# First expert tile loaded from the routing stage, a ring for the routed rows, and Gelu written twice by ScalarE

## What was changed

Three things. First, at the end of routing SyncE waits until the table of tiles is known, loads w1 and the biases of the first tile, waits for all scatters (and for the rows of zeros behind each expert's region), and loads the rows of the first tile; only behind that does it store the slots, and the stage ends when that store has landed. The expert stage keeps these buffers as its first of two and begins with w2 of tile 0. Second, the rows kept for the scatters shrink from eight batches to a ring of four, so that the third and the fourth pair wait for the scatters of the first and the second; each pair has a semaphore of its own. Third, in the last stage ScalarE applies Gelu twice to every piece, once into the f32 tile and once into the fp32r tile, and DVE no longer makes the high part; TensorE waits for both Gelus before it writes the bank again.

```diff
-        h_rows = m.sb("h_rows", [P, B, TT, D])
+        h_rows = m.sb("h_rows", [P, B // 2, TT, D])
...
+        tiles_known = m.sem("tiles_known")
...
-        scattered = m.lasting_sem("scattered")
+        scattered = [m.lasting_sem(f"scattered{i}") for i in range(PAIRS)]
...
                     row = eng.value_load(tail_row[0:1, e:e + 1], min_val=e * REGION, max_val=e * REGION + TOK)
                     eng.dma_start(k["x_slots"][ds(row, SLOTS), :].rearrange("(p j) d -> p (j d)", p=P), zeros[:]
                                   ).then_inc(tails_stored, 16)
+                eng.wait_ge(tiles_known, 1)
+                expert = eng.value_load(k["tile_expert"][0:1, 0:1], min_val=0, max_val=NE - 1)
+                load_w1(eng, w, k["first_w1"], expert).then_inc(k["first_w1_loaded"], 16)
+                load_b1(eng, k, k["first_b1"], expert).then_inc(k["first_bias_loaded"], 16)
+                load_b2(eng, w, k["first_b2"], expert).then_inc(k["first_bias_loaded"], 16)
+                first_row = eng.value_load(k["tile_row"][0:1, 0:1], min_val=0, max_val=N_ROWS - SLOTS)
+                eng.wait_ge(tails_stored, 16 * (NE + 1))
+                for done in scattered:
+                    eng.wait_ge(done, 16 * 2 * T2)
+                load_slots(eng, k, k["first_x"], first_row).then_inc(k["first_x_loaded"], 16)
                 eng.wait_ge(rows_known, 1)
                 eng.dma_start(k["slots"].rearrange("i p n -> p i n"), row_i[:]).then_inc(slots_stored, 16)
                 for h in two:
@@ -602,7 +613,6 @@
                 eng.wait_ge(gaps_stored, 16 * (PAIRS + 1))
                 eng.wait_ge(mask_stored, 16 * (PAIRS + 1))
                 eng.wait_ge(slots_stored, 16)
-                eng.wait_ge(tails_stored, 16 * (NE + 1))
...
                 def rows_out(i, h):
+                    again = isinstance(i, int) and i >= PAIRS // 2
+                    if again:
+                        eng.wait_ge(scattered[i - PAIRS // 2], 16 * 2 * T2)
                     eng.wait_ge(rows_ps, 2 * i + h + 1)
                     for j in two:
-                        last = eng.copy(h_rows[:, ds(2 * i + h, 1), 2 * j:2 * j + 2, :].rearrange("p o t d -> p (o t d)"),
+                        last = eng.copy(h_rows[:, ds(2 * i + h - (B // 2 if again else 0), 1), 2 * j:2 * j + 2, :].rearrange("p o t d -> p (o t d)"),
                                         turn_bank[h][j][:])
                     last.then_inc(rows_sb, 1)
...
                             eng.indirect_dma_start(k["x_slots"], bass.IndirectOffsetOnAxis(slot_i[:, i, t, j:j + 1], 0),
-                                                   h_rows[:, 2 * i + t // TT, t % TT, :], None).then_inc(scattered, 16)
+                                                   h_rows[:, (2 * i + t // TT) % (B // 2), t % TT, :], None).then_inc(scattered[i], 16)
...
-                eng.wait_ge(scattered, 16 * 2 * T2 * PAIRS)
+                for done in scattered:
+                    eng.wait_ge(done, 16 * 2 * T2)
...
                 eng.tensor_copy(k["tile_row"][:], t_row[:])
                 step(eng.tensor_scalar(t_e[:], t_e[:], float(NE - 1), None, ALU.min))
                 step(eng.tensor_copy(k["tile_expert"][:], t_e[:]))
+                eng.sem_inc(tiles_known, 1)
...
-        w1 = [m.sb(f"w1{h}", [P, DC, FF]) for h in two]
+        w1 = [k["first_w1"], m.sb("w1", [P, DC, FF])]
...
-        x = [m.sb(f"x{h}", [P, SJ, D]) for h in two]
+        x = [k["first_x"], m.sb("x", [P, SJ, D])]
...
+                def bring_x(n, h):
+                    load_slots(eng, k, x[h], first_row(n)).then_inc(x_loaded[h], 16)
+
+                def bring_w1(n, h):
+                    load_w1(eng, w, w1[h], expert(n)).then_inc(w1_loaded[h], 16)
+
+                def bring_w2(n, h):
+                    load_w2(eng, w, w2[h], expert(n)).then_inc(w2_loaded[h], 16)
+
+                def bring_bias(n, h):
+                    e = expert(n)
+                    load_b1(eng, k, b1[h], e).then_inc(bias_loaded[h], 16)
+                    load_b2(eng, w, b2[h], e).then_inc(bias_loaded[h], 16)
+
+                bring_w2(0, 0)
+                bring_x(1, 1)
+                bring_w1(1, 1)
+                bring_w2(1, 1)
+                bring_bias(1, 1)
 
...
-                        eng.wait_ge(hid_sb, FC * b + f + 1)
+                        eng.wait_ge(hid_high, FC * b + f + 1)
...
-                        eng.activation(hid[:, f, :], up_bank[f % 2][:], ACT.Gelu_apprx_sigmoid, bias=k["b1"][:, f:f + 1]
-                                       ).then_inc(hid_sb, 1)
+                        for dst in (hid, hid_hi):
+                            last = eng.activation(dst[:, f, :], up_bank[f % 2][:], ACT.Gelu_apprx_sigmoid, bias=k["b1"][:, f:f + 1])
+                        last.then_inc(hid_high, 1)
...
-                        eng.wait_ge(hid_sb, FC * b + f + 3)
-                        eng.tensor_copy(hid_hi[:, f, :], hid[:, f, :]).then_inc(hid_high, 1)
-                        eng.wait_ge(hid_high, FC * b + f + 1)
+                        eng.wait_ge(hid_high, FC * b + f + 3)
                         eng.tensor_tensor(hid_lo[:, f, :], hid[:, f, :], hid_hi[:, f, :].bitcast(F32), ALU.subtract
                                           ).then_inc(hid_split, 1)
...
+def moe_ahead(nc, ctx, k):
+
+    m = Mem(nc, ctx, "moe_ahead", k)
+    for name, shape in (("w1", [P, DC, FF]), ("b1", [P, FC]), ("b2", [P, D]), ("x", [P, SLOTS // P, D])):
+        k["first_" + name] = m.sb(name, shape)
+    for name in ("w1", "bias", "x"):
+        k[f"first_{name}_loaded"] = m.lasting_sem(f"{name}_loaded")
+
+
+def load_w1(eng, w, dst, expert):
+    return eng.dma_start(dst[:], w["L1_cond_exp_w1"][ds(expert, 1)].rearrange("o (c p) f -> p (o c) f", p=P))
+
+
+def load_w2(eng, w, dst, expert):
+    return eng.dma_start(dst[:], w["L1_cond_exp_w2"][ds(expert, 1)].rearrange("o (f p) d -> p (o f) d", p=P))
+
+
+def load_b1(eng, k, dst, expert):
+    return eng.dma_start(dst[:], k["b1_cols"][ds(expert, 1)].rearrange("o p f -> (o p) f"))
+
+
+def load_b2(eng, w, dst, expert):
+    return eng.dma_start(dst[:], w["L1_cond_exp_b2"][ds(expert, 1), :].to_broadcast([P, D]))
+
+
+def load_slots(eng, k, dst, row):
+    return eng.dma_start(dst[:], k["x_slots"][ds(row, SLOTS), :].rearrange("(p j) d -> p j d", j=SLOTS // P))
+
+
...
+            moe_ahead(nc, first_sems, k)
```

More of the change, by code:

```diff
@@ L1062, in stage_moe @@
         two = range(2)
-        w1 = [m.sb(f"w1{h}", [P, DC, FF]) for h in two]
+        w1 = [k["first_w1"], m.sb("w1", [P, DC, FF])]
         w2 = [m.sb(f"w2{h}", [P, FC, D]) for h in two]
-        b1 = [m.sb(f"b1{h}", [P, FC]) for h in two]
-        b2 = [m.sb(f"b2{h}", [P, D]) for h in two]
+        b1 = [k["first_b1"], m.sb("b1", [P, FC])]
+        b2 = [k["first_b2"], m.sb("b2", [P, D])]
         w1_hi, w1_lo = ([m.sb(f"w1_{part}{h}", [P, DC, FF], F32R) for h in two] for part in ("hi", "lo"))
         w2_hi, w2_lo = ([m.sb(f"w2_{part}{h}", [P, FC, D], F32R) for h in two] for part in ("hi", "lo"))
-        x = [m.sb(f"x{h}", [P, SJ, D]) for h in two]
+        x = [k["first_x"], m.sb("x", [P, SJ, D])]
         xT_hi, xT_lo = (m.sb(f"xT_{part}", [P, DC, SLOTS], F32R) for part in ("hi", "lo"))
@@ L1076, in stage_moe @@
         down_bank = m.ps("down_bank")
-        w1_loaded, w2_loaded = ([m.sem(f"{name}_loaded{h}") for h in two] for name in ("w1", "w2"))
-        bias_loaded, x_loaded = ([m.sem(f"{name}_loaded{h}") for h in two] for name in ("bias", "x"))
+        w2_loaded = [m.sem(f"w2_loaded{h}") for h in two]
+        w1_loaded, bias_loaded, x_loaded = ([k[f"first_{name}_loaded"], m.sem(f"{name}_loaded1")]
+                                            for name in ("w1", "bias", "x"))
         w1_high, w2_high = m.sem("w1_high"), m.sem("w2_high")
@@ L1113, in _ @@
                 first_row = lambda n: table(k["tile_row"], n, N_ROWS - SLOTS)
[L1115 to L1130, removed]
                 def store(n, h):
@@ L1150, in body @@
                         eng.sem_inc(passed_sp, 1)
-                        load_x(n + 2, h)
-                        load_w1(n + 2, h)
+                        bring_x(n + 2, h)
+                        bring_w1(n + 2, h)
                         eng.wait_ge(w2_split, Q * (n + 1))
                         eng.sem_inc(passed_sp, 1)
-                        load_w2(n + 2, h)
+                        bring_w2(n + 2, h)
                     eng.wait_ge(out_ready, n + 1)
@@ L1159, in body @@
                     if after:
-                        load_bias(n + 2, h)
+                        bring_bias(n + 2, h)
                 each_tile(eng, body)
@@ L1998, in stage_ffn @@
         z_ready, zT_ps, hT_sb, hT_split = m.sem("z_ready"), m.sem("zT_ps"), m.sem("hT_sb"), m.sem("hT_split")
-        up_ps, hid_sb, hid_high, hid_split = m.sem("up_ps"), m.sem("hid_sb"), m.sem("hid_high"), m.sem("hid_split")
+        up_ps, hid_high, hid_split = m.sem("up_ps"), m.sem("hid_high"), m.sem("hid_split")
```

(2 more changed lines are left out.)

## The program it belongs to

```python
x = layernorm(x + adapter(x, domain))                      # L0: down 256->64, gelu, expert 64->64, up 64->256

h = style(layernorm(x), subject)                           # L1: mixture of experts, 8 experts, top 2
probs = softmax(h @ router_w);  gates, idx = top_k(probs, 2);  gates /= gates.sum(-1)
hid = relu(einsum('nd,edf->nef', h, exp_w1) + exp_b1)      # 256 -> 1024
y = einsum('ned,ne->nd', einsum('nef,efd->ned', hid, exp_w2) + exp_b2, combine)
x = x + y

a = ln(x) * (1 + scale) + shift                            # L2: attention with 16 heads of 16, mask and bias
x = x + softmax(q @ k.T / 4 + bias, masked) @ v @ Wo + bo
f = (ln(x) * g2 + beta2) @ W1 + b1                         # 256 -> 1024
x = x + (f * sigmoid(1.702 * f)) @ W2 + b2                 # 1024 -> 256

x = rotate_pairs(x, theta, phi)                            # L3
```

## The kernel as it stood

| | |
|---|---|
| median of 3 runs | 1887.48 us (1887.13 to 1890.65) |
| profiled execution | 1887.79 us, span 1886.0 us |
| busy, whole span | PE 85%, DVE 79%, ACT 66%, POOL 47% |
| 180.0 to 218.9 us, end of routing | PE 0.02 us busy, DVE 16.31, ACT 5.18, POOL 22.22 |
| 227 to 300 us, first expert tiles | PE 71.81 of 73.00 us busy, clock 0.96 |
| 300 to 400 us, expert stage | PE 97.41 of 100.00 us busy, clock 1.00 |
| 1692.0 to 1725.6 us, one body of the last stage | PE 30.30 of 33.60 us busy, clock 0.90 |
| 1757.5 to 1788.1 us, one body of the last stage | PE 27.26 of 30.60 us busy, DVE 23.91, ACT 10.66, POOL 10.38; clock 1.00 |
| slots stored (L599), first rows of an expert tile loaded (L1116) | issued at 192.16 and 216.18 us; a transfer of L1116 takes 2.7 us from issue to landing (median) |
| rows kept for scattering (L771), third and fourth pair | written at 148.92 and 173.58 us; last scatter of the first and the second pair issued at 131.01 and 162.46 us |

### One profiled run, no edit

The page is one execution under the profiler, slowest core; times in us unless marked ns, Lnnn a source line. Parts: engine busy times, 40 slices in busy tenths (PEclk is TensorE's granted clock), DMA queues, the critical chain, the costliest instruction groups (busy, mean ns, idle before and its releaser), DMA issues. The chain is left out here.

```text
span 1886.0 us, 38458 instructions
## 1 busy us (share of the span) xinstructions
PE 1597.9 (85%) x10427; PEld 1304.1 (69%) x10427; DVE 1482.8 (79%) x3399; ACT 1238.0 (66%) x2362; POOL 890.6 (47%) x652
## 2 busy tenths in 40 slices
PE   5754299999999993656499999999999999698988
PEld 3332299999999992545367777777777777487877
DVE  4785388888888883655399999999999999477785
ACT  2576166666666661444399999999999999223231
POOL 2257300000000004565488998989899987123232
PEclk9786599999999996877699999999999999799999
DMA  2545567666766654776798888888888886112110
GB/s 61 206 158 190 197 207 228 218 210 223 231 222 213 217 176 132 234 231 213 215 281 270 262 269 258 269 260 266 268 259 270 259 260 191 48 34 58 42 45 23
DMA packets 290433, 371.37 MB, mean 197 GB/s; under 512 B 66773, under 2 KB 176278, under 8 KB 289878
## 3 DMA queue, kind: packets, MB, share of 16 engines
q1 hardware_dynamic: 283990, 353.95, 60.3%
q0 software_dynamic: 6400, 16.92, 2.7%
HBM read 301.76 MB, written 69.03 MB: 197 GB/s over the span
## 5 line engine op out<-in xcount | busy, mean ns | idle before, releaser
L1882 ACT ACTIVATE att_probs<-att_negated,att_neg_max 128x512 f32<-128x512 f32 x512 | 373.1, 729 | 24.9 <-DVE att_neg_max L1929 24.9
L1938 DVE TENSOR_TENSOR att_pT_lo<-att_pT_bank,att_pT_hi 128x512 fp32r<-128x512 f32 x512 | 351.2, 686 | 0.4 <-ACT att_pT_hi L1890 0.3
L1426 POOL DMA_INDIRECT qkv_e_row<-scratch_e_rows,qkv_slots x64 | 64.4, 1007 | 554.0 <-DMA qkv_slots<-scratch_slots 537.3
L1836 PE MATMUL att_pT_bank<-kept_ident,att_probs 128*128 128x128 f32 x2048 | 307.8, 273 | 0.0
L1890 ACT CAST att_pT_hi<-att_pT_bank 128x512 fp32r<-128x512 f32 x512 | 296.1, 579 | 7.0 <-PE att_pT_bank L1836 1.4
L1836 PEld LDWEIGHTS att_pT_bank<-kept_ident,att_probs 128*128 128x128 f32 x2048 | 256.4, 141 | 43.7 <-issue 0.7
L1827 PE MATMUL att_score_bank<-att_qk 128*128 128x512 f32 x512 | 241.5, 472 | 25.2 <-DMA att_qk<-scratch_qk_rows 22.4
L1235 ACT ACTIVATE moe_hid<-moe_up_bank,moe_b 128x256 f32<-128x256 f32 x312 | 131.1, 471 | 173.8 <-PE moe_up_bank L1193 163.7
L1848 PE MATMUL att_mix_bank<-att_pT_hi,att_v 128*33 128x512 f32 x512 | 222.9, 435 | 1.1 <-ACT att_mixed L1896 1.1
L1848 PE MATMUL att_mix_bank<-att_pT_lo,att_v 128*33 128x512 f32 x512 | 202.5, 396 | 0.0
L1207 PE MATMUL moe_down_bank<-moe_w_hi,moe_hid_hi 128*128 128x256 f32 x624 | 182.3, 292 | 11.2 <-DVE moe_hid_lo L1272 11.1
(11 more groups left out here) (346 smaller groups left out, 4133.2 us busy)
## 6 DMA issues: line engine op xcount, KB each, us to landing
moe_w<-in_L_cond_exp_w_dram SPq DMA_DIRECT2D x78, 1024.0 KB, 7.1
attention_ahead_bias<-in_fside_Bx16xSxS_dram SPq DMA_DIRECT2D x64, 1024.0 KB, 5.9
att_bias<-in_fside_Bx16xSxS_dram SPq DMA_DIRECT2D x64, 1024.0 KB, 6.1
att_qk<-scratch_qk_rows SPq DMA_DIRECT2D x384, 64.0 KB, 5.1
moe_x<-scratch_x_slots SPq DMA_DIRECT2D x39, 256.0 KB, 2.7
scratch_e_rows<-moe_out SPq DMA_DIRECT2D x39, 256.0 KB, 2.1
scratch_v_rows<-qkv_v_parts SPq DMA_DIRECT2D x8, 1056.0 KB, 9.3
att_v<-scratch_v_rows SPq DMA_DIRECT2D x128, 66.0 KB, 4.7
```

Of the source, the lines that this page charges most:

```text
L1426: eng.indirect_dma_start(e_row[h][j][:, t, :], None, k["e_rows"], bass.IndirectOffsetOnAxis(slots[h][:, 2 * t + j:2 * t + j + 1], 0)).then ...
L1836: last = eng.transpose(pT_bank[s % 4][:, c * P:(c + 1) * P], probs[s % 4][:, c * P:(c + 1) * P], k["ident"][:])
L1882: eng.activation(probs[s % 4][:], negated[s % 4][:], ACT.Exp, bias=neg_max[s % 4][:], scale=-1.0).then_inc(probs_ready, 1)
L1938: eng.tensor_tensor(pT_lo[j % 2][:, :, cols], pT_bank[s % 4][:].rearrange("p (c q) -> p c q", q=P), pT_hi[j][:, :, cols].bitcast(F32), ALU ...
```

## Measured

New time over old: 0.9819, so faster.

The changed kernel takes 1854.54 us (median of 4 runs, 1852.22 to 1856.79) against 1888.44 us before (4 runs, 1887.13 to 1890.65): the ratio is 0.9819, with a 95% interval of 0.9802 to 0.9836, or 34 us less. The forecast was 1867.5 us, which is 20 us less than before, so the direction was right and the gain was 1.7 times what was forecast.

A forecast was written before the change was run, and what follows sets the result against it. It took DVE to hold each batch body of the last stage. From 1887.5 us it took 17 for that stage and 3 between the stages, giving 1867.5 us; no range, but a slower case near 1890 us.

The forecast's parts named there:

- The six bodies at the full clock: Last stage: taking six DVE casts from ahead of the heads saves 2.4 us for each of six bodies, 14 us.
- The clock: Whole kernel: a lower granted clock under the denser matmuls may take a part of the gain; no size given.
- The last batch and the first body: Last stage: DVE's end in the last batch moves by about 2.7 us; TensorE's first body doesn't wait and gains nothing.
- The end of routing: Between routing and experts: early loads gain 8 us, the slots' store takes back about 4; 4 us are left.
- The store: End of routing: behind the scatters, its issue and landing of nearly 3 us, with the load ahead, cost about 4 us.
- The late w2: Start of the expert stage: a later w2 may take 1 us of the 4 us left from routing.
- The ring: Routing: costs nothing, as the third and fourth pair write after the scatters that they wait for have landed.
- The strongest way to a slower kernel: Last stage: a Gelu pair could need 1.7 us, 0.3 more for each of 64 pieces, ending near 1890 us; no chance given.

## Looking back

### Why the prediction was right in its direction and short by 14 us

**What the change is worth, and the main cause.** The kernel became 34 us faster (1888.44 to 1854.54), and most of it comes from the last stage: with that part alone it took 1860.87 us against 1886.89 in the same place, 26 us less. There DVE made eight casts per batch that ScalarE makes now by applying Gelu a second time. With ScalarE's second Gelu in place but the eight casts per batch still made, into a tile that nobody reads, the kernel took 1880.78 us: 20 of the 26 us were gone. So the main cause is that DVE's casts ahead of the next batch's heads are gone: TensorE no longer waits 3.1 us per batch for DVE, which gives 15 us in six bodies, and no longer runs matmuls at half its clock behind that wait, which gives 8 us more.

**The six bodies at the full clock: right.** A body is the work on one batch in the last stage; six of the eight have a batch in front and one behind. The prediction read that TensorE stood idle for 3.1 us of a 30.6 us body, waiting for DVE's low part of the heads, and forecast 2.4 us less a body. A body went from 30.6 to 28.1 us, 2.5 less, and the idle time ahead of Wo from 3.1 to 0.2 us. Its reading that DVE's low parts stay slow beside GpSimd held as well: in the changed kernel one took up to 2.88 us where GpSimd worked on the same batch (2.77 us before), and 0.69 us alone. The Trainium skill, SBUF — State Buffer, section "SBUF: two separate sides", tells of a pair of ports that a GpSimd operation, or a DVE operation with two SBUF inputs beside a GpSimd one that reads SBUF, holds for its whole length while the other waits; the trace agrees.

**The clock: the step that failed.** The sum had no term for it. The prediction took the 30.6 us body as the model of all six and named the granted clock only as something that denser matmuls might lower. Its own table had a body of 33.6 us at a clock of 0.90. In the kernel before, four bodies of six ran their 24 matmuls with Wo in 4.66 or 5.49 us instead of 3.12, at half the full 2.4 GHz for part or all of them (granted clock 0.50 over the longest), each right behind the 3.1 us gap; together those bodies were 8.3 us longer than 30.6 each. After the change no body shows it. That the long gap brings it was shown with DVE's work left as it was: with the heads treated two pieces earlier, which split the gap into two of 0.9 to 1.0 us, all six bodies ran at a clock of 1.00 and the kernel took 1869.65 us against 1886.89, 17 us less. The count over the six middle bodies of all kernels goes the same way:

| TensorE's longest gap in a body | bodies with slow matmuls behind it |
|---|---|
| 3.07 to 3.09 us (kernel before; kernel with only routing changed) | 9 of 12 |
| 2.53 to 2.62 us (casts kept as waste) | 1 of 6 |
| 0.9 to 1.0 us (heads two pieces earlier) | 0 of 6 |
| 0.2 us or less (changed kernel; last stage alone) | 0 of 12 |

So 8.3 us of the missing 14 are a term that the sum lacked. They are those of one execution: 17 runs of the kernel before took 1883.6 to 1894.3 us, the four slowest of them with a mean clock of 0.917 or 0.918 where all 17 lie between 0.917 and 0.924, so the number of slow bodies may differ from run to run.

A row of short waits can do it too. With the heads two pieces earlier, TensorE waited four times for 0.22 to 0.45 us in the last batch, and the next 3.4 us ran at a clock of 0.50; that batch took 36.0 us instead of 34.2. The same four waits left the clock at 1.00 in the kernel before. So the table tells how often a body with such a gap was hit, and no length below which a wait is safe.

The Trainium skill, TensorE: Matmul & The Clock Gate, section "HAM oscillation — how this bites in real kernels", says that a long wait without matmuls sends the clock back to half and that the matmuls behind it pay for it; the trace agrees for waits of 3.1 us, and shows it once each behind a wait of 2.54 us and behind the row of short ones. The Trainium skill, TensorE: Matmul & The Clock Gate, section "What's actually happening", says that what watches TensorE's activity is free-running and doesn't reset when a kernel starts. By that the same gap could be caught in one body and missed in the next; 9 of 12 and 1 of 6 fit that, but no run here controls where a gap falls, so it isn't shown.

**The last batch and the first body: nearly right.** The last batch was forecast to gain 2.7 us and gained 1.7 (34.18 to 32.51). The first body, said to gain nothing, became 0.8 us longer (29.45 to 30.29). It took 29.97 to 30.29 us in the three kernels with the second Gelu and 29.22 to 29.45 in the three without, so ScalarE's second Gelu has a small price there.

**The end of routing: right on the load, wrong on the store.** The loads ahead of the stage were said to be worth 8 us, and the store of the slots, moved behind the scatters, to take back 4 of them. The first expert matmul came 19.62 us after the last scatter before and 12.08 us after it in the changed kernel, 7.5 us sooner. The store took back nothing: from the last scatter to the next stage's first load 8.83 us passed before, with the slots stored 24 us ahead of that load, and 8.92 us with the store behind the scatters. The prediction assumed that the old stage ended as soon as the scatters had landed. They had landed by 208.20 us in the changed kernel, 2.6 us after the issue of the last, when the load that waits for them was issued, and 6.3 us passed from there to the next stage's first load; the store is issued inside them and makes them no longer. What fills them isn't shown. The late w2, taken as 1 us, fits the 1.1 us by which the stretch from the first expert matmul to the end of the experts grew (494.2 to 495.3 us): in the first 18 us of it TensorE waited 1.7 us for low parts of the hidden layer, and not at all before, while ScalarE's first casts of w2 had waited 3.83 us for their transfer. No run moves w2 alone. Net, 6.4 us in the trace where 3 were forecast. By itself this part measured 5.2 us less (1881.68 against 1886.89 us, interval 3 to 9 us).

**The ring: right.** Said to cost nothing, it cost nothing that can be seen: the last scatter was issued at 205.6 and 206.4 us in the two kernels with the ring, at 206.3 to 207.6 us in the four without.

**The strongest way to a slower kernel: it didn't come.** This was a pair of Gelus slower than TensorE makes a piece. It needed 1.7 us for a pair of Gelus. Their records last 0.69 and 0.68 us but the second starts 0.59 us after the first, so that a pair takes 1.27 us, under TensorE's 1.37 us a piece.

**What is left.** The traces differ by 35.5 us, of which the last stage is 24.2 (15.1 in six bodies at the full clock, 8.3 of clock, 1.7 of the last batch, less 0.8) and the end of routing with the experts 6.4. The other 4.9 us: the last scatter was issued 1.8 us earlier, and the stretch from the gathers to the last stage took 3.1 us less. The latter stretch, which the change doesn't touch, takes 906.1 to 910.1 us over the six kernels, whatever was changed, so its 3.1 us are variation between kernels and runs. As to the 1.8 us, the last scatter moves by 1.3 us among the four kernels without the ring; whether the change has a part in them isn't shown.

### What to carry to other kernels

When the engine that feeds TensorE is late once in a loop, price the gap twice: once as idle time, and once as matmuls at the half clock behind it, read from the same instructions' length in every turn of the loop that the trace has, and not from one. Before moving work to another engine, try moving its place: here one number in the order of the work gave 17 of the 26 us that the second Gelu gave. Before charging for a store that is moved to the end of a stage, measure what already separates the last work of that stage from the first of the next: here 8.8 us, and the store issued 3.0 us into them made them 0.1 us longer.

### What the hardware showed that was not expected

A gap of 3.08 us sometimes lowered TensorE's clock and sometimes didn't, in one execution and in the same loop: Wo's 24 matmuls took 3.12, 4.66 or 5.49 us behind it. A gap shorter by half a microsecond, 2.5 to 2.6 us, was followed by slow matmuls once in six. Four waits of 0.22 to 0.45 us, within 3.6 us, were followed by 3.4 us at the half clock in one kernel and by none in two others. Two Gelus of 128x512 that read the same PSUM bank, one behind the other, take 1.27 us for two, not 2 x 0.69.
